# 4-bit gate and up weights kept unscaled in one bf16 array, with their group scales applied to the PSUM banks between the groups

## The edit

Gate and up words become bare 4-bit values in a single bf16 array, `gu`, where a value has no low part. So an input group takes two matmuls instead of three. The scales are used as ratios of neighbouring groups: after group k a bank is multiplied by scale k over scale k+1 in place, and the next group is added to it. ScalarE does this for gate and up after group 0 and for gate after group 2; VectorE does both at once after group 1 (one operation over two banks) and up after group 2. The last scale goes into the silu and the product. The parts of two hidden groups are interleaved, with three pairs of banks. The down weights keep their high and low arrays. Around this, both stages are written out instead of looped, the high part of the hidden values is made on GpSimd, the sum of the magnitudes of a ternary matrix on ScalarE, the rounding to ternary is done by two VectorE operations after the hidden groups instead of among them, and in the last block five of the eight context pieces move behind the hidden groups. Stage 1 has 11 chunks of 1,024 gate and up columns and 8 of 704 down columns instead of 22 of 768, and all four contexts are split on VectorE.

```diff
-CHUNKS = 22
-CHUNK = PACKED // CHUNKS
+GU_CHUNKS, DOWN_CHUNKS = 11, 8
+GU_CHUNK, DOWN_CHUNK = GU // GU_CHUNKS, F2 * D // DOWN_CHUNKS
+WORDS = [(c * GU_CHUNK, GU_CHUNK) for c in range(GU_CHUNKS)] + [(GU + c * DOWN_CHUNK, DOWN_CHUNK) for c in range(DOWN_CHUNKS)]
+WIDEST = max(GU_CHUNK, DOWN_CHUNK)
+NO_SCALE = 2.0 ** -60
...
+        def words_to_weights(c):
+            first, size = WORDS[c]
+            if first < GU:
+                act.wait_ge(masked, c + 1)
+                top = word[:, c % RING, 0:size].bitcast(F16).rearrange("p (c h) -> p c h", h=2)[:, :, 1]
+                act.activation(core.gu[:, first:first + size], top, ACT.Copy, scale=FP4_IN_F16).then_inc(w_hi_done, 1)
+            else:
+                act.wait_ge(w_ready, c - GU_CHUNKS + 1)
+                act.activation(core.down_hi[:, first - GU:first - GU + size], word[:, c % RING, 0:size].bitcast(F32),
+                               ACT.Copy).then_inc(w_hi_done, 1)
...
+        def scale_words(c):
+            first, size = WORDS[c]
+            b = c % RING
+            dve.wait_ge(masked, c + 1)
+            top = word[:, b, 0:size].bitcast(F16).rearrange("p (c h) -> p c h", h=2)[:, :, 1]
+            dve.scalar_tensor_tensor(word[:, b, 0:size].bitcast(F32), top, FP4_IN_F16 * WS, chunk_scale[:, b, 0:size],
+                                     ALU.mult, ALU.mult).then_inc(w_ready, 1)
...
+        def ratios():
+            dve.wait_ge(scales_in, 16)
+            flat = lambda m: m[:].rearrange("p f k -> p (f k)")
+            dve.tensor_scalar(flat(scale_zero), scale_in[:], 0.0, NO_SCALE, ALU.is_equal, ALU.mult).then_inc(ratio_step, 1)
+            dve.wait_ge(ratio_step, 1)
+            dve.tensor_tensor(flat(scale_all), scale_in[:], flat(scale_zero), ALU.add).then_inc(ratio_step, 1)
+            dve.wait_ge(ratio_step, 2)
+            dve.reciprocal(flat(scale_inverse), flat(scale_all)).then_inc(ratio_step, 1)
+            dve.wait_ge(ratio_step, 3)
+            dve.tensor_tensor(core.gu_ratio[:, :, 0:KT - 1], scale_all[:, :, 0:KT - 1], scale_inverse[:, :, 1:KT], ALU.mult)
+            dve.tensor_scalar(core.gu_ratio[:, 0:F2, KT - 1:KT], scale_all[:, 0:F2, KT - 1:KT], 1 / XS, None, ALU.mult)
+            dve.tensor_scalar(core.gu_ratio[:, F2:2 * F2, KT - 1:KT], scale_all[:, F2:2 * F2, KT - 1:KT], H2S / XS, None,
+                              ALU.mult)
...
+        split_context(0)
+        split_context(1)
+        statistics(0)
+        split_context(2)
+        normalise(0)
+        split_context(3)
...
+    def parts(b):
+        for f in range(F2 + 1):
+            for of, k in ((f, 0), (f - 1, 2), (f, 1), (f - 1, 3)):
+                if 0 <= of < F2:
+                    yield of, k
...
+            pool.tensor_copy(hh[:, f, :], h[:, n % HRING, :]).then_inc(hh_done, 1)
...
+        def scale_gate(b, f, k):
+            act.wait_ge(g_mm, part_at[b, f, k] + 1)
+            act.activation(ps_g[:, f % BANKS, :], ps_g[:, f % BANKS, :], ACT.Copy, scale=core.gu_ratio[:, f, k:k + 1])\
+                .then_inc(scaled_by_act, 1)
+
+        def scale_up(b, f):
+            act.wait_ge(u_mm, part_at[b, f, 0] + 1)
+            act.activation(ps_u[:, f % BANKS, :], ps_u[:, f % BANKS, :], ACT.Copy, scale=core.gu_ratio[:, F2 + f, 0:1])\
+                .then_inc(scaled_by_act, 1)
+
+        def gate(b, f):
             n = F2 * b + f
-            half = bass.ds((b + f) % 2, 1)
-            act.wait_ge(g_mm, n + 1)
-            act.wait_ge(h_done, AHEAD + n - 1)
-            act.activation(sg[:, half, :], ps_g[:, half, :], ACT.Silu).then_inc(sg_done, 1)
-            act.wait_ge(h_done, AHEAD + n + 1)
-            act.activation(hh[:, bass.ds(f, 1), :], h[:, half, :], ACT.Copy).then_inc(hh_done, 1)
+            act.wait_ge(g_mm, part_at[b, f, KT - 1] + 1)
+            if n > 1:
+                act.wait_ge(h_done, n - 1)
+            act.activation(sg[:, n % 2, :], ps_g[:, f % BANKS, :], ACT.Silu, scale=core.gu_ratio[:, f, KT - 1:KT])\
+                .then_inc(sg_done, 1)
...
+        def sum_part(b, part):
+            act.wait_ge(staged_in[part], 32 * (b + 1))
+            if part == 0 and b > 0:
+                act.wait_ge(piece_done, PIECES * b)
+            if part > 0:
+                act.wait_ge(abs_done, BT * b + part)
+            act.activation(rounded[:].rearrange("p a c -> p (a c)"), core.stage[:, 2 * PIECE * part:2 * PIECE * (part + 1)],
+                           ACT.Abs, accum_out=part_abs[:, part:part + 1]).then_inc(abs_done, 1)
...
+            act.activation(core.tern[:, b, p * PIECE:(p + 1) * PIECE], rounded[:, p % 2, :], ACT.Identity,
+                           bias=core.const[:, 5:6], saturate=False).then_inc(piece_done, 1)
...
-        def product(bank, b, first_col):
-            for k in range(KT):
-                cols = bass.ds(k * 2 * I2 + first_col, P)
-                x_hi, x_lo = (xt[:, bass.ds(b % 2, 1), part, k, :].rearrange("p a t -> p (a t)") for part in range(2))
-                pe.matmul(bank, core.w_hi[:, cols], x_hi, start=(k == 0), stop=False)
-                pe.matmul(bank, core.w_hi[:, cols], x_lo, start=False, stop=False)
-                mm = pe.matmul(bank, core.w_lo[:, cols], x_hi, start=False, stop=(k == KT - 1))
-            return mm
-
-        def hidden(b, f):
+        def product(bank, b, f, k, first_col):
+            cols = slice(k * 2 * I2 + first_col, k * 2 * I2 + first_col + P)
+            x_hi, x_lo = (xt[:, b % 2, part, k, :] for part in range(2))
+            pe.matmul(bank, core.gu[:, cols], x_hi, start=(k == 0), stop=False, skip_group_check=True)
+            return pe.matmul(bank, core.gu[:, cols], x_lo, start=False, stop=True, skip_group_check=True)
...
+            for f, k in parts(b):
+                pair(b, f, k)
+                if b > 0 and (f, k) == (0, 0):
+                    down(b - 1, BT - 1, 7, 9)
+                if b > 0 and (f, k) == (0, 1):
+                    down(b - 1, BT - 1, 9, F2)
+                if (f, k) == (F2 - 2, 3):
+                    down(b, 0, 0, 2)
+                if (f, k) == (F2 - 1, 2):
+                    down(b, 0, 2, 4)
+                if last and (f, k) == (BT, 3):
+                    pe.wait_ge(diag_done, 1)
+                    pe.matmul(ps_t[:, 0, 0].rearrange("p k t -> p (k t)").bitcast(F32)[:, 0:P], core.ones[:], diag[:],
+                              start=True, stop=True).then_inc(limit_mm, 1)
+            down(b, 0, 4, F2)
+            if last:
+                down(b, 1, 0, F2)
+                down(b, 2, 0, F2)
+                down(b, 3, 0, F2)
+            else:
+                transposes(b, 0)
+                down(b, 1, 0, 4)
+                pe.wait_ge(all_abs_done, b + 1)
+                pe.matmul(ps_limit[:, 0:1], core.ones[:], all_abs, start=True, stop=True).then_inc(limit_mm, 1)
+                down(b, 1, 4, F2)
+                transposes(b, 1)
+                down(b, 2, 0, F2)
+                transposes(b, 2)
+                down(b, 3, 0, 4)
+                transposes(b, 3)
+                down(b, 3, 4, 7)
...
+        def scale_both(b, f):
+            dve.wait_ge(g_mm, part_at[b, f, 1] + 1)
+            dve.wait_ge(u_mm, part_at[b, f, 1] + 1)
+            ratio = core.gu_ratio[:, f:f + F2 + 1:F2, 1:2].broadcast_to([P, 2, BLOCK])
+            dve.tensor_tensor(ps_gu[:, f % BANKS], ps_gu[:, f % BANKS], ratio, ALU.mult).then_inc(scaled_by_dve, 1)
+
+        def scale_up_late(b, f):
+            dve.wait_ge(u_mm, part_at[b, f, 2] + 1)
+            dve.tensor_scalar(ps_u[:, f % BANKS, :], ps_u[:, f % BANKS, :], core.gu_ratio[:, F2 + f, 2:3], None,
+                              ALU.mult).then_inc(scaled_by_dve, 1)
...
+            dve.scalar_tensor_tensor(h[:, n % HRING, :], ps_u[:, f % BANKS, :], core.gu_ratio[:, F2 + f, KT - 1:KT],
+                                     sg[:, n % 2, :], ALU.mult, ALU.mult).then_inc(h_done, 1)
...
-            dve.tensor_scalar(below[:], core.stage[:, cols], limit[:, 1:2], None, ALU.is_lt).then_inc(below_done, 1)
...
-            dve.scalar_tensor_tensor(signs[:], core.stage[:, cols], limit[:, 0:1], below[:], ALU.is_gt, ALU.subtract,
...
+            dve.tensor_scalar(rounded[:, p % 2, :], core.stage[:, cols], w_inverse[:], INT_MAGIC, ALU.mult, ALU.add)\
+                .then_inc(piece_left, 1)
...
+            dve.tensor_scalar(rounded[:, p % 2, :], rounded[:, p % 2, :], INT_MAGIC - 1, INT_MAGIC + 1, ALU.max, ALU.min)\
+                .then_inc(rounded_done, 1)
...
+                if last and f >= F2 - IN_HIDDEN:
+                    context(f - (F2 - IN_HIDDEN))
+            if last:
+                for t in range(BT):
+                    mean_square(BT * b + t)
+                    finish(BT * b + t)
+                    for p in range(IN_HIDDEN, PIECES)[2 * t:2 * t + 2]:
+                        context(p)
+                continue
+            all_parts(b, ALU.add, BT * (b + 1), BT)
+            mean_square(BT * b)
+            finish(BT * b)
+            normalise(b, 1)
```

(200 more changed lines are left out.)

761 lines of the change are left out of this document (325 added, 436 removed).

## The program it belongs to

```python
def _dequant_fp4(packed_i32, scales_f16, group_size):      # group_size = 128
    vals = _FP4_LUT[nib].reshape(out_f, in_p * 8)          # 0, .5, 1, 1.5, 2, 3, 4, 6 and their negatives
    return vals * jnp.repeat(scales_f16.astype(jnp.float32).T, group_size, axis=1)
# H = 512 (four groups of 128), I = 1408 (eleven groups)
gate_up = jnp.einsum('bsh,oh->bso', x, dequant(gate_up_packed, gate_up_scales))
gate, up = gate_up[..., :I], gate_up[..., I:]
h = jax.nn.silu(gate) * up
y = jnp.einsum('bsi,hi->bsh', h, dequant(down_packed, down_scales))
return y / jnp.sqrt(jnp.mean(y * y, axis=-1, keepdims=True) + 1e-6)
...
x = x + tanh(g_xattn[0]) * experts(layernorm(x), tok, ctx)          # stage 1
x = x + tanh(g_ffn[0]) * fp4_layer(layernorm(x), ...)               # stage 2
x = x + tanh(g_xattn[1]) * context(layernorm(x), ctx, mask)         # stages 3 and 4
x = x + tanh(g_ffn[1]) * ternary_layer(layernorm(x), ...)
```

## Baseline

| | |
|---|---|
| time, median of 3 runs | 852.28 us (851.93 to 853.46) |
| span of the profiled execution | 851.3 us |
| PE busy | 724.0 us (85%), 3,795 matmuls |
| VectorE busy | 631.7 us (74%) |
| ScalarE busy | 389.0 us (46%) |
| GpSimd busy | 420.2 us (49%) |

### One profiled run, no edit

The page is one execution under the profiler, slowest core; times in us unless marked ns, Lnnn a source line. Parts: engine busy times, 40 slices in busy tenths (PEclk is TensorE's granted clock), DMA queues, the critical chain, the costliest instruction groups (busy, mean ns, idle before and its releaser), DMA issues. The chain is left out here.

```text
span 851.3 us, 15032 instructions
## 1 busy us (share of the span) xinstructions
PE 724.0 (85%) x3795; PEld 340.2 (40%) x3796; DVE 631.7 (74%) x1089; ACT 389.0 (46%) x576; POOL 420.2 (49%) x591
## 2 busy tenths in 40 slices
PE   0678788763989999899989999979479999999997
PEld 0234344331434444444434444434134444444443
DVE  7699999974474278636864378885579999999984
ACT  5256665651233222331224112110258787878874
POOL 4457777544232252324332343453346867677741
PEclk9999999996899999999999999989799999999999
DMA  5545555846911120111102020000100000000001
GB/s 198 149 115 134 145 156 130 270 123 175 263 33 59 43 64 17 49 49 54 45 25 74 25 75 0 0 0 0 50 0 13 13 25 25 12 25 12 27 13 38
DMA packets 21312, 57.94 MB, mean 68 GB/s; under 512 B 2592, under 2 KB 5408, under 8 KB 20640
## 3 DMA queue, kind: packets, MB, share of 16 engines
q1 hardware_dynamic: 15808, 42.35, 16.8%
q0 software_dynamic: 5472, 15.21, 6.5%
HBM read 48.38 MB, written 9.18 MB: 68 GB/s over the span
## 5 line engine op out<-in xcount | busy, mean ns | idle before, releaser
L799 POOL TENSOR_TENSOR s_hl<-s_h,s_hh (+2 forms) x44 | 54.4, 1236 | 106.5 <-ACT s_hh L871 106.5
L871 ACT ACTIVATE s_hh<-s_h x44 | 27.7, 630 | 142.1 <-DVE s_h L1037 142.1
L1037 DVE SCALAR_TENSOR_TENSOR s_h<-s_ps_u,s_sg (+1 forms) x44 | 30.3, 690 | 81.3 <-PE s_ps_u L938 68.4
L936 PE MATMUL s_ps_g<-s_xt,w_hi 128*128 (+1 forms) x176 | 69.4, 394 | 5.4 <-issue 4.0
L961 PE MATMUL s_ps_y<-w_hi,s_hh 128*128 128x512 bf16 x176 | 67.7, 384 | 5.2 <-POOL s_hl L799 5.2
L937 PE MATMUL s_ps_g<-s_xt,w_hi 128*128 (+1 forms) x176 | 69.5, 395 | 0.0
L938 PE MATMUL s_ps_g<-s_xt,w_lo 128*128 (+1 forms) x176 | 69.1, 393 | 0.0
L962 PE MATMUL s_ps_y<-w_lo,s_hh 128*128 128x512 bf16 x176 | 67.7, 385 | 0.0
L963 PE MATMUL s_ps_y<-w_hi,s_hl 128*128 128x512 bf16 x176 | 67.6, 384 | 0.0
L1509 PE MATMUL s_ps_g<-tern,s_xqt 128*128 128x512 fp8e4 x256 | 66.6, 383 | 0.9 <-ACT s_xqt L1425 0.9
L936 PE MATMUL s_ps_u<-s_xt,w_hi 128*128 (+1 forms) x176 | 66.8, 380 | 0.0
(11 more groups left out here) (283 smaller groups left out, 1825.8 us busy)
## 6 DMA issues: line engine op xcount, KB each, us to landing
stage<-staged SPq DMA_DIRECT2D x32, 512.0 KB, 3.4
tern<-packed SPq DMA_DIRECT2D x22, 384.0 KB
chunk_scale<-scales SPq DMA_DIRECT2D x22, 192.0 KB
stage<-ctx_t SPq DMA_DIRECT2D x4, 1024.0 KB, 9.9
out<-resid SPq DMA_DIRECT2D x16, 256.0 KB, 2.0
resid<-x SPq DMA_DIRECT2D x3, 1024.0 KB, 10.3
resid<-rows_after_experts POOLq DMA_DIRECT2D x3, 1024.0 KB, 13.4
resid<-rows_after_experts POOLq DMA_DIRECT2D x4, 256.0 KB, 5.7
```

What stands on the lines that cost most here:

```text
L799: pool.tensor_tensor(hl[:, bass.ds(f, 1), :].rearrange("p a t -> p (a t)"), h[:, bass.ds((b + f) % 2, 1), :].rearrange("p a t -> p (a t)") ...
L936: pe.matmul(bank, core.w_hi[:, cols], x_hi, start=(k == 0), stop=False)
```

## Expected

The prediction took stage 1 as bound by VectorE and stage 2 by PE (TensorE). From 852 us it took 29 us for stage 2 and 18 us for stage 1, giving 805 us, range 782 to 832.

## On the chip

The edit saved 2.6% of the run time.

The kernel with the change takes 829.96 us (829.15 to 830.63), before 852.31 us: ratio 0.974, 95% interval 0.972 to 0.975, so 22 us faster. The forecast was 47 us.

What follows compares the result with a forecast made beforehand.

Steps and rivals of the forecast that it cites:

- 18 us from stage 1: Stage 1: scaling falling away (14 us), low parts (4 us), a shrinking xl, less 2 us for a context split; together -18 us.
- 29 us from stage 2: Stage 2: 75 us of matmuls saved, 17 us lost at block ends and 29 us in the last block; net -29 us.
- the scaling of the words that falls away: Stage 1, VectorE: scaling goes for 11,264 of 16,896 columns at 951 ns per 768, saving 14 us.
- closing low parts: Stage 1: 4 us of closing low parts fall away.
- may shrink: Stage 1: xl's 2.25 us may shrink without GpSimd's low parts beside gate and up chunks, until PE binds.
- The matmul term: Stage 2: 8 of 24 matmuls go from each of 44 hidden groups, 352 x 0.21 = 75 us of bound time.
- The scalings: Hidden groups: new VectorE operations of 1.2 and 0.7 us, 2.6 us with the product, hidden under 3.4 us of PE.
- The rival: Stage 2: scaling round trips keep hidden groups at 5.1 us while block ends stay crowded; about 862 us; slower given 0.05.
- The mis-sized term: Block ends: some 30 us of VectorE against 26 of PE; 5 to 6 us lost in each of three blocks, 17 us.
- The last block: Stage 2's last block: VectorE binds through context pieces, maxima and scalings; loses about 10 us, beside its 19 of the 75.

## Looking back

### Why the prediction was right in its direction and wrong in its size

The forecast was 805 us: 18 us from stage 1 and 29 us from stage 2. Measured are 829.96 us against 852.31, under half of the forecast gain: by the borders in the traces stage 1 gave 33.1 us and stage 2 took 9.2 us. So stage 1 gained 15 us more than was forecast and stage 2 38 us less. That the time still lies inside the stated range of 782 to 832 us is luck: the two misses have opposite signs.

**The main cause of the gain is stage 1, where GpSimd no longer works beside VectorE's xl**, the subtraction that makes the low part of the tokens. The prediction named stage 1 as bound by VectorE and counted 14 us for the scaling of the words that falls away, 4 us for closing low parts, and some 2 us for xl, which "may shrink". It is the other way round. Before, xl took 2.56 us in most slots, because GpSimd's low part of the 4-bit chunk ran beside it; after the change it takes 0.69 us. One slot of the kernel before:

```profile
102.49 2.56 DVE L569 TENSOR_TENSOR xl<-tern,xh 128x512 f16<-128x512 f32 x1
...
102.84 1.66 POOL L366 TENSOR_TENSOR w_lo<-tern,w_hi 128x768 f32 x1
```

With the low part cut to 16 columns in the kernel before and all else kept, the 18 slot steps took 106 us instead of 137 (after the change 111), and the kernel 831.0 instead of 853.6 us, though a memset for the experiment put the first xl off by 7 us and the way from the last xl to stage 2 grew by 5 us. With the scaling cut to 16 columns instead, the kernel gained only 3.5 us: the scaling had been hidden behind GpSimd's inverse root, for which VectorE then waited. The step that failed was to price a VectorE operation by its busy time in a stage whose cycle runs through another engine, and not to ask why a subtraction of 512 columns takes 2.25 us on average where its neighbour of the same shape takes 0.69. Of the 33.1 us, 25.9 lie in the slots, which TensorE now bounds at 6.2 us each; 4.4 come from the first xl standing at 26.1 instead of 30.5 us, and 2.8 from the last xl to stage 2, where there are fewer chunks. These last two were not tried apart.

Merely moving the low part behind xl gave 837.1 instead of 853.2 us: the next chunk's shift, which then ran beside it, rose from 0.62 to 1.51 us on average. The Trainium skill, "SBUF — State Buffer", section "SBUF: two separate sides", says that VectorE and GpSimd share a pair of ports as an exclusive lock, which a VectorE operation takes in a fast two-port mode, or with two SBUF inputs while GpSimd reads SBUF, that whichever starts first gets it, and that the other is blocked for the whole instruction. The trace agrees that one operation bears the whole wait: xl has two SBUF inputs and ends 0.55 us after the low part, which itself keeps its 1.66 us, while in the kernel after the down weights' low part (114.40 to 115.92 us) runs beside a product of a PSUM bank (0.69 us) and a statistic (0.68 us), and neither is longer than elsewhere. It doesn't agree on the order: xl is recorded as starting 0.35 us before the low part, and it is xl that waits. The measurement decides, and here the recorded starts don't tell which operation gets the ports.

**The matmul term came in for the first three blocks.** 352 matmuls fewer at 0.21 us are 75 us, of which 56 us fall to these blocks; their hidden groups, from the first gate matmul to the end of the last up product, took 142.2 us instead of 200.3, 58 us less. That the two numbers are so near is in part luck, as other work crossed that border: 60 down matmuls came in (13 us by an estimate at 0.21 us each), and the transposes of the next tokens went out. In the middle of a hidden phase TensorE is nearly full after the change (19.2 of 20 us). In the last block, where VectorE is busy 51.3 us of the hidden phase's 60.2, nothing of it shows: it took 57.2 us before.

**The scalings fit under TensorE's time, but not for nothing.** They were put at 1.2 and 0.7 us and hidden by the interleaving; they take 1.23 and 0.75 us. TensorE waits 18 us for them in stage 2, 11 of it in the last block. With all of them cut to 16 columns the kernel took 815.4 instead of 830.0 us, 7.5 us of it in the first three blocks; the prediction had counted nothing for this there. The rival, in which the round trips pace the hidden groups at the old 5.1 us, did not come true in these blocks: 44.0 and 49.1 us for eleven groups are 4.0 and 4.5 us each.

**The mis-sized term, and the main cause of the missing gain, is the end of a block.** The prediction saw that the rounding, moved behind the hidden groups, would fill VectorE, and put the loss at 5 to 6 us in each of three blocks, 17 us in all, by setting VectorE's sum of some 30 us (the terms that it names make 27.4) against TensorE's 26. From the last up product to the next block it is 46.9, 46.7 and 46.6 us after the change, where it was 28.5 us three times before: 55 us lost in all and not 17, though 24 down matmuls of each block moved away from there (the transposes of the next tokens came in). The sum was not what missed, as VectorE is busy in only 26.5 of the first 46.9 us. What the prediction had wrong was the overlap: it let VectorE and TensorE run side by side, where each tile waits for the one before it on three engines. From the square of one tile to the square of the next runs a serial chain (RMS finish, normalising, three pieces of rounding on VectorE, the copy of the last piece on ScalarE, which only then squares), 12.3 us long, of which VectorE works 9.5. TensorE needs 7.1 us for a tile, and its waits at the transposes alone are 44 us. With the rounding cut to 16 columns the chain fell to 8.5 us and the kernel to 804.6 us; with TensorE's transposes merely placed later, 829.6 us, nothing changed, so the chain and not TensorE's order costs. The cut gave the three blocks 27 us back; at 255.7 us they still took 9 us more than the 246.8 us that the forecast had for them with the rounding at full width.

Two more things lengthen the end of a block, and neither was tried apart. The first tile also stands behind four sums of magnitudes that the change put on ScalarE: TensorE has finished its down product at 231.5 us, ScalarE squares it at 235.3, and the other two blocks show the same 3.8 us. And in the chain one rounding operation takes 1.53 us instead of 0.69 beside GpSimd's subtraction for the next tokens (242.99 to 244.66 us), which is stage 1's slowdown once more. The waits also slowed the work after them: the granted clock is 0.90 and 0.76 in the two windows of a block's end where it had been 1.00 in mid stage, and after a wait of 4 us matmuls follow each other at 0.43 us instead of 0.22 for some 3 us, the pace of the lower of the clock's two levels, 1.2 instead of 2.4 GHz. So the first three blocks, forecast 39 us shorter, are 3.4 us shorter.

**The last block** was forecast to lose about 10 us net, as VectorE has the context pieces as well. It lost 12.6: the hidden phase is 3.0 us longer, and behind it five pieces stand among the RMS finishes, which VectorE ends at 577 us, where TensorE's last down matmul began before 559. Narrowing the scalings gave 5.9 us of this block back; the place of the pieces was not tried.

### What to carry to other kernels

An operation far slower than its twin of the same shape is a question to settle before any sum: look at what GpSimd does in that moment, and whether the change takes it away. Where work moves to a place where each piece waits for the last across three engines, add up the chain from one tile to the next and compare that with the bottleneck's time per tile; sums of busy time can stand well under the span and the stage still loses. And a cut in the bottleneck's work buys only down to the next longest cycle: here the 58 us that the hidden groups of three blocks gave back went into the ends of the blocks, where 12 us chains stood.

### What the runs showed of the hardware that was not expected

VectorE's slowdown beside GpSimd is not spread: it falls whole on one operation, 1.87 us on xl (2.56 instead of 0.69 us) or 1.08 us on a shift (1.70 instead of 0.62 us), while products with one PSUM input run beside the same kind of GpSimd subtraction at full speed. It can fall on an operation with next to nothing to do: where the low part came a little earlier in the slot, a product of one column with two SBUF inputs took 2.28 us instead of 0.16 (at 155.89 us of the kernel before, the low part from 156.49 to 158.15), and xl of that slot took its 0.69 us. And 17 us of VectorE's busy time in a stage where VectorE is 95% busy were worth 3.5 us.
